# The output projection of linear attention as three products of rounded parts and remainders

## The edit

`wproj` is staged, rounded on ScalarE and its remainder taken on VectorE as a fifteenth piece of the preparation, in place of being loaded whole. `lin_at` becomes a pair: ScalarE writes the rounded part, and VectorE, at the end of stage 4, subtracts it from bank 1 to give the remainder, and only then is `lin_at_ready` signalled. The projection becomes three `F32R` products per block of 128 channels in place of one plain fp32 product.

```diff
-wproj=sb("wproj", [P, KC, C])
+wproj=split("wproj", [P, KC, C])
...
+        stages.append((io["wproj"].rearrange("p k c -> p (k c)"),
+                       [h[:, :, :].rearrange("p k c -> p (k c)") for h in weights.wproj]))
         first = 2 * KC
-        whole = ((weights.wproj, "wproj"), (weights.wgate, "wgate"), (weights.row_bias, "row_bias"))
+        whole = ((weights.wgate, "wgate"), (weights.row_bias, "row_bias"))
...
-        lin_at = sb("lin_at", [P, KC, S])
+        lin_at = split("lin_at", [P, KC, S])
...
-                            mm = multiply(ps[:, t * C:t * C + C], lin_at[:, :, t * P:t * P + P], wproj, KC)
+                            mm = multiply(ps[:, t * C:t * C + C], part(lin_at, slice(t * P, t * P + P)), wproj, KC)
...
-                        act.activation(flat(lin_at), score[1][:, :], ACT.Copy).then_inc(lin_at_ready, 1)
+                        act.activation(flat(lin_at[0]), score[1][:, :], ACT.Copy).then_inc(lin_at_rounded, 1)
...
+            def linear_rest(n):
+                dve.wait_ge(lin_at_rounded, n + 1)
+                dve.tensor_tensor(flat(lin_at[1]), score[1][:, :], plain(flat(lin_at[0])), ALU.subtract
+                                  ).then_inc(lin_at_ready, 1)
...
                         if j == 3:
                             linear_out(p + 1, link)
+                        if j == 4:
+                            linear_rest(p + 1)
```

More of the change, by code:

```diff
@@ L134, in decoder_kernel @@
             weights = Weights(
-                wqkv=split("wqkv", [P, KC, 3 * C]), wproj=sb("wproj", [P, KC, C]), wq=split("wq", [P, KC, XF]),
+                wqkv=split("wqkv", [P, KC, 3 * C]), wproj=split("wproj", [P, KC, C]), wq=split("wq", [P, KC, XF]),
                 wk=split("wk", [P, KC, XF]), wv=split("wv", [P, KC, XF]), wo=split("wo", [P, PAIRS, C]),
@@ L488, in attention_and_router @@
         lin_a_ready, lin_at_ready, z_ready = sem("lin_a_ready"), sem("lin_at_ready"), sem("z_ready")
+        lin_at_rounded = sem("lin_at_rounded")
         x_bias_ready, l_var_ready, l_rstd_ready = sem("x_bias_ready"), sem("l_var_ready"), sem("l_rstd_ready")
```

## The computation

```python
out = jnp.einsum('bhnd,bhde->bhne', q, kv) * z
out = jnp.transpose(out, (0, 2, 1, 3)).reshape(b, n, c)
out = jnp.einsum('bnc,oc->bno', out, Wproj) + bproj      # 256 x 256 by 256 x 256, per batch
x = _layernorm(x + out)
```

## Where the time went without the edit

| | |
|---|---|
| median time | 2639.03 us |
| profiled execution, its own time / span | 2639.82 us / 2637.9 us |
| TensorE busy | 2554.8 us (97%) |
| VectorE / ScalarE / GpSimd busy | 1663.3 (63%) / 1658.8 (63%) / 1468.0 us (56%) |
| `wproj` products, per record | 256 records, mean 398 ns |
| mean granted TensorE clock | 0.987 |

### Profiler output for the unedited kernel

How to read it: one execution, slowest core, us unless ns; L and a number is a source line. 1 busy time by engine, 2 the same in 40 slices (tenths; PEclk the granted TensorE clock), 3 DMA queues, 4 the chain that set the end, 5 groups by cost and what they waited for, 6 DMA issues and landing times. The chain is left out here.

```text
span 2637.9 us, 64807 instructions
## 1 busy us (share of the span) xinstructions
PE 2554.8 (97%) x17680; PEld 2018.9 (77%) x17680; DVE 1663.3 (63%) x6261; ACT 1658.8 (63%) x4560; POOL 1468.0 (56%) x1446
## 2 busy tenths in 40 slices
PE   7979999999999999999999999999999999994998
PEld 6857777777777777777777777777777777773997
DVE  3335666666666666666666666666666666653675
ACT  3336666666666666666666666666666666663664
POOL 1125666666666666666666666666666666652122
PEclk9989999999999999999999999999999999996999
DMA  7651111111111111111111111111111111102341
GB/s 262 216 184 38 47 50 49 47 41 41 41 47 46 47 42 48 43 45 44 42 43 44 43 44 40 44 42 41 41 32 38 44 42 42 38 24 76 137 168 69
DMA packets 119966, 165.39 MB, mean 63 GB/s; under 512 B 55574, under 2 KB 69910, under 8 KB 117742
## 3 DMA queue, kind: packets, MB, share of 16 engines
q1 hardware_dynamic: 106350, 142.77, 18.0%
q0 software_dynamic: 6656, 11.93, 1.2%
q10 hardware_dynamic: 6912, 10.10, 1.1%
HBM read 115.83 MB, written 58.03 MB: 66 GB/s over the span
## 5 line engine op out<-in xcount | busy, mean ns | idle before, releaser
L1260 POOL TENSOR_SCALAR prob<-prob,inv_total 128x333 f32<-128x333 f32 x512 | 597.6, 1167 | 676.8 <-DVE inv_total L1007 672.8
L1001 DVE CUSTOM_DVE_ANT_0 masked<-score,mask_add 128x333 f32<-128x333 f32 x1024 | 475.7, 502 | 588.1 <-PE score L703 569.9
L890 ACT ACTIVATE prob<-masked,low 128x333 f32<-128x333 f32 x1024 | 576.1, 565 | 253.8 <-DVE low L1001 253.8
L897 ACT ACTIVATE prob_t<-prt 128x384 f32<-128x384 f32 x1024 | 476.4, 494 | 278.5 <-PE prt L726 276.7
L726 PE MATMUL prt<-consts,prob 128*128 128x128 f32 x3072 | 466.5, 274 | 2.5 <-POOL prob L1260 2.1
L739 PE MATMUL score<-prob_t,v_s 128*64 128x256 f32 (+1 forms) x3072 | 388.6, 387 | 0.9 <-ACT prob_t L897 0.7
L726 PEld LDWEIGHTS prt<-consts,prob 128*128 128x128 f32 x3072 | 355.1, 141 | 25.8 <-issue 3.3
L703 PE MATMUL score<-k_s,q_s 64*128 64x333 f32 x2048 | 362.1, 470 | 0.0
L1234 POOL TENSOR_SCALAR mask_add<-mask_in 128x1024 bf16<-128x1024 uint8 x256 | 274.5, 1072 | 27.8 <-DMA mask_in<-in_mask 6.3
L739 PEld LDWEIGHTS score<-prob_t,v_s 128*64 128x64 f32 (+1 forms) x3072 | 198.1, 136 | 109.8 <-issue 0.9
L1012 DVE TENSOR_SCALAR prob<-prob,inv_total 128x333 f32<-128x333 f32 x512 | 242.3, 473 | 18.2
(11 more groups left out here) (199 smaller groups left out, 5687.5 us busy)
## 6 DMA issues: line engine op xcount, KB each, us to landing
mask_in<-in_mask SPq DMA_DIRECT2D x128, 256.0 KB, 2.8
v_s<-gv_dram SPq DMA_DIRECT2D x64, 154.0 KB
k_s<-gk_dram SPq DMA_DIRECT2D x256, 38.5 KB, 1.8
gk_dram<-gk_out ACTq DMA_DIRECT2D x40, 231.0 KB, 4.0
slots_dram<-row SPq DMA_DIRECT2D x16, 514.0 KB, 8.3
slots_in<-slots_dram SPq DMA_DIRECT2D x8, 1028.0 KB, 5.7
gv_dram<-gv_out SPq DMA_DIRECT2D x16, 512.0 KB, 3.2
x_t_in<-in_x_t SPq DMA_DIRECT2D x32, 256.0 KB, 2.6
```

The costliest lines, as they stand in the source:

```text
L890: act.activation(prob[:, m, 0:NK], masked[:, m, :], ACT.Exp, bias=low[:, c:c + 1], scale=-1.0, accum_out=total[:, c:c + 1]).then_inc(prob_ ...
L897: act.activation(prob_t[:, i, :, t * P:t * P + P], prt[m % 2][:, 0:PW].rearrange("p (k q) -> p k q", k=3), ACT.Copy).then_inc(prob_t_ready, 1)
L1001: dve.tensor_tensor_reduce(masked[:, m, :], score[m][:, 0:NK], mask_add[:, c % (4 * RING), :], -SCALE, 3e38, ALU.add, ALU.min, low[:, c:c ...
L1260: pool.tensor_scalar(prob[:, m, 0:NK], prob[:, m, 0:NK], inv_total[:, c:c + 1], None, ALU.mult).then_inc(pool_weighted, 1)
```

## Forecast, written ahead of the run

The prediction took TensorE to bound the loop, busy for all 69.50 us of a period. Its terms summed as 2639.0 - 9.6 (loop) + 0.6 (preparation) = 2630.0 us, range 2626 to 2634.

## Timing with the edit

Change in run time: -0.36%.

The kernel after the change takes 2629.63 us (median of six runs, 2628.58 to 2632.07) against 2640.06 us of six runs of the kernel before: a ratio of 0.9964, 95% interval 0.9954 to 0.9974, so 0.26% to 0.46% faster. The forecast was 2630.0 us. The profiled execution took 2629.21 us with a span of 2627.4 us; that of before had a span of 2637.9 us.

A forecast was written before the change was run, and what follows sets the result against it.

The forecast's parts named there:

- TensorE bounds the loop, and what comes off its stream comes off the time: In one loop period TensorE is busy for all of 69.50 us, so what leaves its stream comes off the time.
- The new group costs what a like group costs, 1.53 us: Projection: twelve F32R products take 1.53 us, like the query projection's group, in place of 1.84 us for plain fp32.
- the loop's term: Projections in 31 attending periods: 0.31 us saved in each, 9.6 us in all.
- VectorE's remainder is hidden, with some 2 us to spare: Before stage 5: VectorE's added 0.69 us subtraction ends by about 1050.2, some 2 us are spare, no new wait expected.
- a remainder on the path: Before stage 5: late remainder, TensorE waits 0.69 us in 31 periods, net loss 0.38 us each, about 2651 us; slower: 0.03.
- In the first period the remainder about cancels the faster products: First period, which attends to nothing: the 0.69 us subtraction stands on the path and about cancels the faster products.
- The extra piece costs 0.6 us at the end of the preparation: Near the end of ScalarE's preparation: the extra piece costs about 0.6 us, all counted as lost.

## Looking back

### Why the prediction was right, and where a term was off

**The main cause.** In each period TensorE's group of products for the projection takes 1.54 us in place of 1.84 us, and after the change TensorE is busy for 2119.88 of the 2120 us from 180 to 2300 us, so the period falls by 0.29 us, from 69.45 to 69.16 us, 31 times: 9.1 us, where the medians differ by 8.9 and 10.4 us (2638.54 and 2640.06 us in two sets of runs before, 2629.63 us after). With the products alone put back to plain fp32, and all else of the change kept, the kernel took 2639.25 us, the time of before and 9.6 us more than after the change. With two of the three products taken away it took 2598.14 us, 31.5 us less than after the change, where 31 times the 0.96 us by which the group shrank is 29.8 us; most of the rest is in the first period, which took 31.81 us in place of 33.65 us. So time on TensorE is time of the kernel here, in both directions.

**"TensorE bounds the loop, and what comes off its stream comes off the time": right.** It was read from a period in which TensorE was busy for all 69.50 us while the others were busy for 44 to 47 us.

**"The new group costs what a like group costs, 1.53 us": right, measured 1.54 us.** The forecast took no rate but the start-to-start time of twelve F32R products of the same shape that already stood in the same period between plain fp32 groups. That included the slower first step: the first product gives way after 0.22 us, the others after 0.12 us. Counting 12 x 0.12 = 1.44 us would have promised 0.1 us a period too much. The saving was put at 0.31 us and was 0.29 us, so the loop's term was 9.1 us rather than 9.6 us.

The ratio can be set beside two places of the Trainium skill. Its page "FP8 and Floating Point Precision", section "TensorE Precision Notes", says that true fp32 takes four passes through the array. The trace agrees: four plain fp32 products take 1.83 us, 0.46 us each, 3.9 times the 0.118 us of one F32R product (eleven steps from 1030.11 to 1031.41, 1.30 us, in the twelve products of the linear attention's query projection before the change). Three passes in place of four would take off a quarter; 1.84 to 1.54 us is 16%, and the slower first step is 0.1 us of the 0.16 us that is missing. The page "TensorE: Matmul & The Clock Gate", section "Back-to-back issue gap", gives N / 2.4 + 2.5 ns as the gap of an isolated product at the full clock, by which 256 columns would take an estimated 109 ns. The products in this trace, each with a weight load of its own, have a step of 118 ns, and the measured step decides here.

**"VectorE's remainder is hidden, with some 2 us to spare": right.** TensorE wants the bank back with the second product of its next scores, and these start 1.79 us after the remainder ends; VectorE itself then waits 2.80 us for them. With the subtraction made twice the kernel took 2630.62 us, the period stayed at 69.16 us, and 1.19 us were still spare, where a remainder on the path would have cost 21 us more.

**"In the first period the remainder about cancels the faster products": right.** That period attends to nothing, so the engines wait for each other: from its first product with `wqkv` to its first transpose of probabilities it took 33.76 us before, 34.37 us with the remainder and plain fp32 products, and 33.65 us after the change.

**"The extra piece costs 0.6 us at the end of the preparation": this term was wrong, no cost shows in the traces.** ScalarE rounds the piece where it waits for TensorE anyway. Its timeline after the change shows 2.37 us of idle time right behind the new copy:

```profile
131.06 0.63 ACT L307 ACTIVATE wproj_hi<-stage 128x512 fp32r<-128x512 f32 x1
134.06 0.39 ACT L324 ACTIVATE gk_out<-gk_ps,gk_bias 128x154 f32<-128x154 f32 x1 [2.37 <-PE gk_ps L251]
```

TensorE's wait at the end of the grid's keys is 0.57 us in both kernels. From the last product of the first group of 512 columns, where both run at their short step, to the last product of the keys it took 133.89 - 21.75 = 112.14 us before and 135.76 - 23.71 = 112.05 us after the change. What moved the start by 1.9 us in the two traces stood ahead of that: the first product came 0.6 us later, and TensorE's products of 512 columns, which begin with a step of 0.43 us, had one of 0.23 us from 23.24 us on after the change and from 19.69 us on before it. Whether the change has a part in this is not settled: the short step begins between 20.18 and 23.24 us in the traces of the four kernels with the piece, and at 19.69 and 20.55 us in the two traces without it.

**What the forecast did not see.** In the last period, whose own work the change leaves as it was, the granted clock fell to one half in both traces of the kernel before in two short stretches (0.50 from 2355.00 to 2356.50 us, 0.51 from 2385.00 to 2387.00 us in the first trace), where the trace after has 1.00. With the longer wait ahead of the second stretch that is 3.1 us of the 10.5 us between the two spans, partly balanced by the 1.9 us at the start. The forecast's 2630.0 us came from 9.6 - 0.6 us against the median of the first three runs of the kernel before; two small errors of opposite sign (0.5 us too much in the loop, 0.6 us for the piece) cancelled in it. That it came within 0.4 us of the measured time is luck; that it lay near 2630 us is not.

### What to carry to other kernels

Where one engine has no idle time in the loop, cost a change of its work by a group of the same operations, shape and neighbours that already stands in the same loop, read from its first start to the start of what follows. That takes in the slower first step behind plain fp32 products (0.22 us in place of 0.12 us here), which a rate per product leaves out. Plain fp32 products give way to three products of parts at a gain of about a sixth of the group here, as long as the engine that makes the remainder has idle time between the rounded copy and the next use of the bank.

### What the runs showed of the hardware

TensorE's granted clock fell behind short waits in some traces and not in others. In the last period TensorE waits 1.45 us and, one stage later, 1.85 us for VectorE; in four of the six traces the scores that follow the second wait take 2.46 to 2.59 us in place of 1.39 us, and in the other two, with the same waits, they do not. Windows of both kernels there (columns as in the window of one period; the granted clock stands behind GpSimd's busy time, as a share of 2.4 GHz), first before, then after:

```profile
2353.00:2356.50 3.50, 3.48 (x17) 2.23 (x17) 0.51 (x3) 0.49 (x1) 1.22 (x2) 0.69 0.00 0
```

```profile
2345.80:2349.30 3.50, 3.50 (x25) 2.57 (x25) 1.15 (x5) 1.09 (x4) 1.19 (x2) 1.00 0.00 0
```

A mean of 0.69 over the stretch is part at 1.2 GHz and part at 2.4 GHz. Some 30 us later it fell again in the two traces of the kernel before, where TensorE had waited 0.66 us for GpSimd; in the other four it waited 0.30 us there, and the clock stayed. From the end of the last projection to the product behind TensorE's last wait for VectorE in that period (1.76 us in all six) it took 106.40 and 106.53 us with two such drops, 104.59 and 104.69 us with one, and 103.44 and 103.45 us with none. So one drop costs 1.1 to 1.3 us, and the two, with the longer wait ahead of the second, cost 3.0 to 3.1 us. The Trainium skill's page "TensorE: Matmul & The Clock Gate", section "What's actually happening", says of the clock that "the default state is throttled, and activity releases the throttle"; that the drops follow waits here agrees with it, though the same waits for VectorE came without a drop in two of the six traces. Differences of 2 us between two traces of this length are therefore not to be read as the work of a change, unless the place in the trace is found.
